# First attention: two float32r parts on row tiles, and feed-forward weights streamed during it

### What is the reference?

```python
DIM, N_HEADS, N_KV_HEADS, INTER = 256, 32, 8, 1024     # hd = 8, N = 1024, B = 2
q = _rope((x @ wq).reshape(B, N, H, hd)); k = _rope((x @ wk).reshape(B, N, J, hd))
v = (x @ wv).reshape(B, N, J, hd)                      # k and v repeated for 4 heads each
scores = einsum('bhqd,bhkd->bhqk', q, k) / sqrt(hd)    # causal mask, -inf
out = einsum('bhqk,bhkd->bhqd', softmax(scores), v) @ wo

x = x + attention_a(_layernorm(x))
x = x + ffn(_layernorm(x))                             # silu(gate) * up, 256 -> 1024 -> 256
x = x + attention_b(_layernorm(x))                     # 16 heads of 16, with biases
x = x + ffn(_layernorm(x))
```

### What does the change do?

q and k are split in two float32r parts instead of three bf16 parts. Each of the four heads has its own 32 partitions: 24 rows of part products, and two rows for the negated maximum. The score products address these partitions alone. S units are all of one head; tiles are combined by widths that fill a bank. Keys get three buffers, as queries have. The transposes at the start and of the maxima are of float32. Feed-forward weights come in 12 pieces of 512 columns, two in each of the first six groups, and GpSimd splits each after a diagonal step. The rope table is asked for before the projection weights.

```diff
-ROW_A = PARTS * DA
-BLOCKS_A = -(-(HEADS_A + KV_A) * ROW_A // P)
+SPLIT = 2
+PAIR_A = SPLIT * DA
+BLOCKS_A = (HEADS_A + KV_A) * PAIR_A // P
...
+HEAD_ROWS = P // HG
+MAX_A = 3 * DA
+RUNS_A = 2
+LOADS_A = 2 * RUNS_A * HG
...
+    for c in range(CHUNKS):
+        first = c * CHUNK
+        if c:
+            for i in range(first, first + CHUNK):
+                units += [(c, h, [(i, 1, 0, NT, False)]) for h in range(HG)]
+        for tiles in ((first + 3,), (first, first + 2), (first + 1,)):
+            segments = [(i, 2 * c, c * NT, (i - first + 1) * P, True) for i in tiles]
+            units += [(c, h, segments) for h in range(HG)]
...
-    scratch_a = nc.dram_tensor("scratch_a", (BLOCKS_A * P, SEQ), BF16).ap()
+    scratch_a = nc.dram_tensor("scratch_a", (BLOCKS_A * P, SEQ), F32).ap()
...
-            QT = att_a_sb("QT", [P, 3, CHUNKS, HG, NT], BF16)
-            KT = att_a_sb("KT", [P, KV_A, SEQ], BF16)
-            work = att_a_sb("work", [P, 3 * HG * NT], F32)
-        PT = work[:, :].rearrange("p (s h q) -> p s h q", s=3, h=HG)
-        w_ffn = work[:, 0:FFN_COLS]
+            QT = att_a_sb("QT", [P, 3, SEQ], F32R)
+            KT = att_a_sb("KT", [P, 3, SEQ], F32R)
+            PT = att_a_sb("PT", [P, 3, HG, NT], F32)
...
-            sp.dma_start(w_ffn[:, 0:2 * KC * INTER].rearrange("p (k n) -> p k n", k=KC),
-                         w_gate_up_in.rearrange("(k p) n -> p k n", p=P)).then_inc(s_in.wffn, 16)
-            sp.dma_start(w_ffn[:, 2 * KC * INTER:].rearrange("p (m n) -> p m n", m=MC),
-                         w_down_in.rearrange("(m p) n -> p m n", p=P)).then_inc(s_in.wffn, 16)
...
-                def load(g, chunks):
...
+                    n = t.stop - t.start
+                    kv = (HEADS_A + g) * PAIR_A
+                    for h in range(HG):
+                        head = (g * HG + h) * PAIR_A
+                        top = h * HEAD_ROWS
+                        high, low = slice(top, top + 2 * DA), slice(top + 2 * DA, top + 3 * DA)
+                        sp.dma_start(KT[high, g % 3, t].bitcast(F32),
+                                     scratch_a[kv:kv + DA, t].unsqueeze(0).broadcast_to([2, DA, n])).then_inc(done, 16)
+                        sp.dma_start(KT[low, g % 3, t].bitcast(F32), scratch_a[kv + DA:kv + 2 * DA, t]).then_inc(done, 16)
+                        sp.dma_start(QT[high, g % 3, t].bitcast(F32), scratch_a[head:head + 2 * DA, t]).then_inc(done, 16)
+                        sp.dma_start(QT[low, g % 3, t].bitcast(F32), scratch_a[head:head + DA, t]).then_inc(done, 16)
 
                 def load_max(g, c):
 
                     sp.wait_ge(s.mT_copied, CHUNKS * g + c + 1)
-                    sp.dma_start(QT[MAX_ROW:MAX_ROW + PARTS, g % 3, c, :, :].rearrange("r h t -> r (h t)"),
-                                 mT[:, :]).then_inc(s.m_loaded, 16)
+                    for h in range(HG):
+                        row = h * HEAD_ROWS + MAX_A
+                        sp.dma_start(QT[row:row + SPLIT, g % 3, c * NT:(c + 1) * NT].bitcast(F32),
+                                     mT[h * SPLIT * CHUNK:(h + 1) * SPLIT * CHUNK, :]).then_inc(s.m_loaded, 16)
...
+                def load_weights(n):
+
+                    wait(sp, s_in.split_low, n - 1)
...
+                    sp.dma_start(dst, src).then_inc((s_in.w_piece0, s_in.w_piece1)[n % 2], 16)
...
                 store((0, CHUNK))
-                sp.wait_ge(s_in.pad, 3)
-                load(0, [0])
+                sp.wait_ge(s_in.pad, 1)
+                load(0, slice(0, NT), s.early)
                 store((CHUNK, TILES))
-                load(0, [1])
+                load(0, slice(NT, SEQ), A_LOADED[0])
                 for g in range(GROUPS_A):
                     load_max(g, 0)
                     if g < GROUPS_A - 1:
-                        load(g + 1, range(CHUNKS))
+                        load(g + 1, slice(0, SEQ), A_LOADED[(g + 1) % 3])
+                    if g < W_GROUPS:
+                        for n in range(W_EACH * g, W_EACH * (g + 1)):
+                            load_weights(n)
                     load_max(g, 1)
...
-            nc.gpsimd.memset(QT[:, :, :, :, :].bitcast(F32), 0.0).then_inc(s_in.pad, 1)
-            nc.gpsimd.memset(KT[0:MAX_ROW, :, :].bitcast(F32), 0.0).then_inc(s_in.pad, 1)
-
-            pool.wait_ge(s_in.values_one, 1)
-            pool.wait_ge(s_in.pad, 2)
-            nc.gpsimd.memset(KT[MAX_ROW:P, :, :].bitcast(F32), ONES_PAIR).then_inc(s_in.pad, 1)
-            pool.wait_ge(s_in.pad, 3)
-
-            pool.wait_ge(s_in.wffn, 32)
-            for n in range(FFN_COLS // NT):
-                piece = slice(n * NT, (n + 1) * NT)
-                nc.gpsimd.tensor_copy(w_high[:, piece], w_ffn[:, piece]).then_inc(s_in.split_high, 1)
-                pool.wait_ge(s_in.split_high, n + 1)
-                nc.gpsimd.tensor_tensor(w_low[:, piece], w_ffn[:, piece], w_high[:, piece].bitcast(F32),
-                                        ALU.subtract).then_inc(s_in.split_low, 1)
+            nc.gpsimd.memset(KT[:, :, :].bitcast(F32), 1.0).then_inc(s_in.pad, 1)
...
+            def split_weights(n):
+
+                piece = slice(n * NT, (n + 1) * NT)
+                pool.wait_ge((s_in.w_piece0, s_in.w_piece1)[n % 2], 16 * (n // 2 + 1))
+                nc.gpsimd.tensor_copy(w_high[:, piece], w_piece[:, n % 2, :]).then_inc(s_in.split_high, 1)
+                pool.wait_ge(s_in.split_high, n + 1)
+                nc.gpsimd.tensor_tensor(w_low[:, piece], w_piece[:, n % 2, :], w_high[:, piece].bitcast(F32),
+                                        ALU.subtract).then_inc(s_in.split_low, 1)
...
+                    if g < W_GROUPS and step in (DIAGONAL[3], DIAGONAL[-1]):
+                        split_weights(W_EACH * g + (step == DIAGONAL[-1]))
...
+            act.dma_start(rope_sb[:, :, :], rope.rearrange("(t p) n -> p t n", p=P)).then_inc(s_in.rope, 16)
             act.dma_start(w_qkv_a[:, :, :], w_qkv_a_in.rearrange("(k p) n -> p k n", p=P)).then_inc(s_in.wa, 16)
-            act.dma_start(rope_sb[:, :, :], rope.rearrange("(t p) n -> p t n", p=P)).then_inc(s_in.rope, 16)
...
-            def copy_parts(q, u, dst, blocks):
+            def split0(q, u):
+
+                wait(act, q.rotated, u + 1)
+                wait(act, q.pt_ready, u - 1)
+                nc.scalar.activation(split_heads(u)[:, :, 0, :], heads_a(qk, u), ACT.Copy).then_inc(q.part0, 1)
+
+            def copy_split(q, u):
                 wait(act, q.pt_ready, u + 1)
-                nc.scalar.activation(dst[:, :, u * P:(u + 1) * P],
-                                     parts_turn(u, blocks).rearrange("p (b t) -> p b t", b=blocks),
+                nc.scalar.activation(parts_T[:, :, u * P:(u + 1) * P],
+                                     split_turn(u)[:, 0:BLOCKS_A * P].rearrange("p (b t) -> p b t", b=BLOCKS_A),
...
-                part0(q, 0, parts_a, heads_a)
-                part1(q, 0, parts_a, heads_a)
+                split0(q, 0)
                 for u in range(TILES):
-                    if u + 1 < TILES:
-                        part0(q, u + 1, parts_a, heads_a)
-                        part1(q, u + 1, parts_a, heads_a)
                     if u + CHUNK < TILES:
                         copy_xT(q, u + CHUNK)
-                    copy_parts(q, u, parts_T, BLOCKS_A)
+                    if u + 1 < TILES:
+                        split0(q, u + 1)
+                    copy_split(q, u)
...
+            def split1(q, u):
+
+                dve.wait_ge(q.part0, u + 1)
+                nc.vector.tensor_tensor(split_heads(u)[:, :, 1, :], heads_a(qk, u), split_heads(u)[:, :, 0, :].bitcast(F32),
                                         ALU.subtract).then_inc(q.parts_ready, 1)
 
...
                 dve.wait_ge(s_in.values_zero, 1)
                 project(0)
-                rest(q, 0, parts_a, heads_a)
                 for t in range(TILES):
-                    if t + 1 < TILES:
-                        project(t + 1)
-                    part2(q, t, parts_a, heads_a)
                     if t == 0:
                         factors(LN[0], (CHUNK, TILES))
                     if t + CHUNK < TILES:
                         norm_qkv(q, t + CHUNK)
                     if t + 1 < TILES:
-                        rest(q, t + 1, parts_a, heads_a)
+                        project(t + 1)
+                    split1(q, t)
...
-                    nc.vector.tensor_scalar(neg_m[:, 0, :, :], m, -1.0, None, ALU.mult).then_inc(s.neg_step, 1)
+                    nc.vector.tensor_scalar(neg_m[:, :, 0, :], m, -1.0, None, ALU.mult).then_inc(s.neg_step, 1)
                     yield
-                    wait(dve, s.neg_step, 2 * n + 1)
-                    nc.vector.scalar_tensor_tensor(out=neg_rest[:, :, :], in0=m, scalar=-1.0, in1=neg_m[:, 0, :, :],
-                                                   op0=ALU.mult, op1=ALU.subtract).then_inc(s.negated, 1)
-                    yield
-                    wait(dve, s.negated, n + 1)
```

(128 more changed lines are left out.)

45 lines of the change are left out of this document (26 added, 19 removed).

### Where does the old version spend its time?

One profiled execution on the slowest core, in us unless ns is written; L12 is line 12 of the kernel. 1 busy time (PEld: TensorE's weight loads), 2 busy tenths in 40 slices (PEclk: granted clock), 3 DMA queues, 4 the chain that ended last, 5 costly groups with the idle time before them and its releaser, 6 DMA issues.

```text
span 561.4 us, 8779 instructions; the slowest of 8 cores (555.6 to 561.4 us)
## 1 busy us (share of the span) xinstructions
PE 448.2 (80%) x3072; PEld 233.1 (42%) x3072; DVE 368.8 (66%) x1117; ACT 275.8 (49%) x415; POOL 92.0 (16%) x104
## 2 busy tenths in 40 slices
PE   0564787899999999999999998999774342398788
PEld 0332222233434343433323677989432100155477
DVE  4799797999999999999921546245456454453133
ACT  1144144467676767676778444062577400065532
POOL 9497010020303030303030100000600000000000
PEclk9978587999999999999999999999989566598879
DMA  7912200101010101010000000000025242000000
GB/s 208 270 43 78 86 21 2 37 3 37 3 38 1 37 3 37 3 36 3 2 3 1 1 1 0 1 1 0 2 43 93 85 95 81 25 3 3 1 1 19
DMA packets 26731, 19.75 MB, mean 35 GB/s; under 512 B 14400, under 2 KB 25536, under 8 KB 26240
## 3 DMA queue, kind: packets, MB, share of 16 engines
q1 hardware_dynamic: 25376, 18.74, 12.4%
q10 hardware_dynamic: 1312, 0.46, 0.4%
HBM read 14.65 MB, written 4.33 MB: 34 GB/s over the span
## 4 chain that ended last, share of the span: by engine, by line
PE 55%; DVE 16%; DMA 9%; ACT 9%; issue 7%; SPq 3%; ACTq 0%; DVEq 0%
PE PS L1297 15%; PE PS L1204 11%; PE PS L1171 9%; PE PS L1188 8%; DMA rope_sb<-in_rope_table 4%; DMA KT_B<-scratch_k 4%; DVE mx L828 3%; DVE parts L715 3%; DVE masked L822 3%; PE PS L1426 2%; ACT parts L537 2%; ACT work L585 2%; SPq L400 2%; PE PS L1414 2%; PE PS L1212 1%
## 5 line engine op out<-in xcount | busy, mean ns | idle before, releaser
L585 ACT ACTIVATE work<-PS 128x1024 f32<-128x1024 f32 (+1 forms) x192 | 147.0, 812 | 77.1 <-PE PS L1188 75.5
L822 DVE CUSTOM_DVE_ANT_0 masked<-PS,mask_wide 128x128 bf16<-128x128 f32 (+3 forms) x256 | 112.9, 485 | 12.7 <-PE PS L1171 11.1
L1171 PE MATMUL PS<-KT,QT 96*128 96x512 bf16 (+3 forms) x384 | 110.1, 346 | 7.2 <-DVE mx L828 3.3
L1188 PE MATMUL PS<-QT,KT 128*128 128x512 bf16 (+3 forms) x384 | 93.0, 333 | 2.4 <-ACT work L585 1.5
L828 DVE TENSOR_REDUCE mx<-PS 128x1 f32<-128x512 f32 x128 | 83.1, 685 | 8.2 <-PE PS L1171 8.1
L1204 PE MATMUL PS<-work,V 128*32 128x512 f32 (+3 forms) x768 | 82.1, 500 | 0.6 <-POOL work L496 0.2
L496 POOL TENSOR_SCALAR_AFFINE_SELECT work<-work 128x512 f32<-128x512 f32 x64 | 40.6, 635 | 220.8 <-ACT work L585 220.8
L1171 PEld LDWEIGHTS PS<-KT,QT 96*128 96x128 bf16 x384 | 32.4, 100 | 87.8 <-DVE mx L822 39.6
L1188 PEld LDWEIGHTS PS<-QT,KT 128*128 128x128 bf16 x384 | 35.2, 99 | 30.3 <-ACT work L585 6.8
L1400 PE MATMUL PS<-KT_B,QT_B 128*128 128x512 bf16 x48 | 21.7, 538 | 25.2 <-DMA KT_B<-scratch_k 24.3
L921 DVE TENSOR_TENSOR h_sb<-gate_sb,PS 128x512 f32<-128x512 f32 (+1 forms) x24 | 14.3, 598 | 34.5 <-ACT gate_sb L616 34.4
(11 more groups left out here) (128 smaller groups left out, 705.1 us busy)
## 6 DMA issues: line engine op xcount, KB each, us to landing
work<-in_w_gate_up SPq DMA_DIRECT2D x1, 2048.0 KB, 16.4
scratch_a<-attn_mem SPq DMA_DIRECT2D x4, 512.0 KB, 3.2
QT<-scratch_a SPq DMA_DIRECT2D x16, 96.0 KB
scratch_k<-attn_mem SPq DMA_DIRECT2D x8, 192.0 KB, 3.8
KT_B<-scratch_k SPq DMA_DIRECT2D x2, 576.0 KB
x<-in_x SPq DMA_DIRECT2D x2, 512.0 KB, 9.5
work<-in_w_down SPq DMA_DIRECT2D x1, 1024.0 KB, 23.6
QT<-scratch_a SPq DMA_DIRECT2D x16, 64.0 KB
```

What stands on the lines that cost most here:

```text
L585: nc.scalar.activation(PT[:, step % 3, 2 * half:2 * half + 2, off:NT], PS[:, 2 * half:2 * half + 2, off:NT], ACT.Exp, scale=SCALE_A).then_ ...
L822: last = nc.vector.tensor_tensor_reduce(out=masked[:, (len(UNITS) * g + n) % 2, x0 * w:(x0 + 1) * w], in0=PS[:, bank, x0 * w:(x0 + 1) * w] ...
L1171: last = nc.tensor.matmul(dst, QT[0:MAX_ROW, g % 3, i // CHUNK, h, i % CHUNK * P:(i % CHUNK + 1) * P], KT[0:MAX_ROW, g, k0:k0 + w], start= ...
L1188: last = nc.tensor.matmul(PS[:, h, off:NT], KT[:, g, j * P:(j + 1) * P], QT[:, g % 3, c, h, off:NT], start=True, stop=True)
```

### How fast was the old version?

| what | before |
|---|---|
| time, median of 3 runs | 565.61 us (563.96 to 566.96) |
| profiled execution, slowest core | span 561.4 us |
| spans of the 8 cores | 555.6 to 561.4 us |
| TensorE busy | 448.2 us (80%) |
| VectorE busy | 368.8 us (66%) |
| ScalarE busy | 275.8 us (49%) |
| GpSimd busy | 92.0 us (16%) |
| granted TensorE clock, 140 to 260 us | 1.00 |

### Faster or slower?

Slower: a run takes 14.6% more time than it did.

| | time, us (median) | ratio to before, 95% interval |
|---|---|---|
| before, 4 runs | 565.32 (563.96 to 566.96) | |
| changed, 4 runs | 648.11 (647.23 to 648.89) | 1.1459 [1.1433, 1.1485] |

The account below looks back on a forecast made before the run. The prediction took TensorE to bound the first attention, with VectorE setting the pace after the change. Gains of 15 (seven groups), 2 (last group) and 11 (start) sum to 28 us: 565.6 becomes about 537, 8 in 10 between 520 and 553.

Parts of the forecast that it names:

- The limit before the change: First attention, 140 to 260 us: bound by TensorE, 59.58 of 60 us busy at full clock, VectorE close behind at 55.30.
- Row tiles take work off TensorE: First attention: transposed-score products on different row tiles can run side by side; if pairs overlap, TensorE loses well over 10%.
- VectorE then sets the pace: First attention: VectorE becomes the limit; a group of four heads falls from about 27.7 to some 25.3 us, seven groups give 15.
- The start: Before the first attention: 5 us before the first projection, 3 for the rope, 8 over eight tiles, 5 given back; net 11.
- the eight tiles: Start: 8 us saved over eight tiles, as GpSimd's work beside VectorE shrinks or leaves and one subtraction of two per tile goes.
- 5 were to be given back: Start: 5 us lost to float32 transposes and 16 loads instead of 6, about 0.4 us each, ahead of the first maxima.
- The named way to the other side: First attention: no row-tile overlap, drains at switches, lower clock in less busy TensorE; 3 us more a group, about 575 us.
- The chance of 0.05 for slower: Whole kernel: chance 0.05 of being slower, beside 0.91 for faster by over 0.5% and 0.04 for within 0.5%.
- The rest of the kernel: The later stages, behind the first attention: claimed to be unchanged.

### Why the prediction failed

**Main cause.** It forecast 537 us and a gain; the kernel took 648.11 us against 565.32. The score products of the first attention now use 24 or 26 of the array's 128 rows, and with them TensorE was granted 0.53 to 0.56 of its clock instead of 1.00. Two runs show it from both sides. The kernel before with nothing changed but the rows of these products (24 and 26 instead of 96 and 128) took 724.45 us at a clock of 0.53 and 0.50. The changed kernel with nothing but these products put on all 128 rows (with an exponential's scale of 0 and the query buffer zeroed first) took 586.29 us at 1.00. That gives back 62 of the 83 us; the other 21 are left because its first attention still takes 273 instead of 242.5 us (a group 31.0 instead of 28.0), against the 10 that its start gains. Why its group is longer stays open.

**The limit before the change: right.** TensorE set the pace, 59.58 of 60 us busy. It still does after the change (58.3 to 58.6 of 60), so every microsecond that the lower clock adds is added to the kernel.

**Row tiles take work off TensorE: right in cycles.** A group of four heads went from 28.0 us at clock 1.00 to 41.1 us at 0.545, which is 22.4 us of full speed if time is taken as inverse to the clock, and an estimated 24.6 if it goes by the kernel before cut to 64 rows, where the same group took 52.05 us at 0.50 and 28.56 at 1.00. With all 128 rows and the same float32r operands it is 31.0, so row tiles save 21 to 28% there, and an eighth to a fifth of the 28.0. The overlap that this rests on was there: at about half clock one transposed product of 512 columns cost 0.36 us on row tiles and 0.51 in the kernel before cut to 24 and 26 rows, where all heads are on the same rows.

**"VectorE then sets the pace", 25.3 us a group: the step that failed.** VectorE's own work was sized well: 73.7 us in 120 us with 2.92 groups is 25.3 a group. (Seven groups at 27.7 less 25.3 are 16.8 us, not 15; against the miss that is nothing.) But the sum put a change of the clock at nothing, without a reason: it took for granted that TensorE's shorter group would be at full speed. At 0.545 of the clock it is 41 us, VectorE waits (38.5 of 60 us busy), and in place of 17 us gained the attention lost 93.5. The 1.00 beside 59.58 of 60 us busy said nothing of products with fewer rows. A finer window of the kernel before already had a busy TensorE at half speed, 3.00 of 3.00 us busy from 70 to 73 us at a clock of 0.50, though only for as long as the clock took to come up.

**The start: right as a sum, by terms that cancel.** 11 us net were forecast, and the first exponential starts 10.4 us earlier. The reasons given hold: without GpSimd's large memsets and weight splits beside them, four normalisations take 1.38 instead of 7.53 us and a subtraction 0.48 instead of 0.89. The sizes do not. The first tile's rope was to come 8 us earlier (5 for the projection, 3 for the table) and came 4.5 (19.09 instead of 23.54); the eight tiles were to save 8 and save 14.7 (to 37.0 instead of 56.2 us); 5 were to be given back, and 8.7 are.

```profile
55.67 0.49 DVE L715 TENSOR_TENSOR parts<-qk_rest,parts 128x320 bf16<-128x320 f32 x1 [0.54 <-ACT parts L537]
```

```profile
19.09 0.49 DVE L755 TENSOR_TENSOR qk<-PS,rope_sb 128x320 f32<-128x320 f32 x1 [2.67 <-PE PS L1151]
...
35.14 0.78 SPq L371
...
35.92 1.11 DVE L742 TENSOR_TENSOR split_a<-qk,split_a 128x320 fp32r<-128x320 f32 x2
...
42.67 0.38 SPq L358
...
48.46 0.63 SPq L371 DMA_DIRECT2D KT<-scratch_a  x1
...
55.88 2.65 SPq L382 DMA_DIRECT2D QT<-mT  x4
```

The first line is of the kernel before, its last subtraction; the others are of the changed one. L371 is the first of 16 loads, L358 the second store: the loads take 7.5 us on the queue ahead of it, as named. Not named were 16 more, 48.46 to 55.88 us, ahead of the loads of the first maxima (L382).

**The named way to the other side: the clock was in it, for another reason and far too small.** It held that row tiles might not overlap, that switches cost drains and that the clock might fall in a less busy TensorE, for 3 us a group and 575 us. The row tiles did overlap, and the clock fell in a TensorE that stayed busy. The group grew by 13.1 us, not 3, and that is after a saving in cycles. Where one group could be seen at both of TensorE's levels (the kernel before cut to 64 rows), it took 52.05 us at 0.50 and 28.56 at 1.00, so the fall can't be priced as a small addition. The chance of 0.05 for slower had no row behind it; none of the profile's rows could say how the clock would answer to fewer rows.

**The rest of the kernel** was called unchanged and took 249.0 instead of 248.0 us.

The Trainium skill, on its page "TensorE: Matmul & The Clock Gate", section "What's actually happening", has the gate follow how busy TensorE has been lately. By the busy time of the profile, the traces here differ: busy 60.00 of 60.00 us with 26-row products at 0.50, and 59.3 of 60 with 128-row products at 1.00. The measurement decides.

### What carries over to other kernels?

Before a matmul is cut to a quarter of the rows, price it at both levels of the clock; where TensorE is the limit, a saving of a fifth in cycles doesn't outweigh half the clock. Zero rows are not wasted if they keep the clock up: the products before had 48 rows of data among their 96, and ran at 1.00; cut to 64 rows, with the same 48 rows of data, the kernel took 640.55 us instead of 565.58. Alternating 24-row and 128-row products costs cycles of its own; count that before narrowing only some of them. It is not always the worst choice: in bf16 the mix took 608.31 us and all narrow 724.45, in float32r 738.88 and 648.11.

### What did the runs show of the hardware?

- Granted clock in the steady part by rows of the score products (maxima, transposed), weighted sums alike in all: 96 and 128 rows 1.00; 128 and 128 rows 1.00; 24 and 128 rows in bf16 0.92 to 1.00, after 0.50 up to 140 us on the slowest core; 24 and 128 rows in float32r 0.50 to 0.98, up and down; 64 and 64 rows 1.00 or 0.50 on different cores at the same time; 24 and 26 rows 0.50 to 0.56. With all products wide, or all narrow, bf16 and float32r came to the same level; with the mix they did not.
- Near the border the time scatters: 715.89 to 756.97 us in seven runs of the changed kernel with its transposed products on 128 rows and the maxima's on 24, where the kernel before stays between 562.86 and 566.96 in twelve. The slowest core was another one from run to run.
- The same group of the kernel with 64 rows: 52.05 us at 0.50, 28.56 at 1.00, a factor of 1.82. At 0.50 it takes 52.06 us with 24 and 26 rows.
- Alternating narrow and wide score products: 31.4 us of full speed a group (bf16), against 28.0 all wide, and 383 matmuls in 60 us at 1.00 against 436. With float32r 216 in 40 us at 0.98, against 262 all wide at 1.00. What share of this is a drain at each change was not measured apart.
- Weight loads of 128 columns with all rows, at 1.00: 189 ns in float32r, 97 ns in bf16.
